# Layer norm's root by logarithm and exponential, and the heads' root polynomial as two quadratics

**Trace summary.** How to read it: one execution, slowest core, us unless ns; L and a number is a source line. 1 busy time by engine, 2 the same in 40 slices (tenths; PEclk the granted TensorE clock), 3 DMA queues, 4 the chain that set the end, 5 groups by cost and what they waited for, 6 DMA issues and landing times.

```text
span 613.2 us, 14464 instructions; the slowest of 8 cores (611.2 to 613.2 us)
## 1 busy us (share of the span) xinstructions
PE 537.0 (88%) x5113; PEld 355.9 (58%) x5122; DVE 477.4 (78%) x1262; ACT 433.9 (71%) x850; POOL 368.8 (60%) x471
## 2 busy tenths in 40 slices
PE   8777899889889988988987888988898899889886
PEld 4335575557556755755743645755665566557554
DVE  2578889888988888896346788898889888888962
ACT  1136877787787778776855558778777877787772
POOL 6258558656855865683032665685577559557750
PEclk9898999999999999999999989999999999999999
DMA  8601022031021120210301310130320221100000
GB/s 251 219 1 69 2 83 92 3 105 69 17 91 69 71 86 20 71 70 2 105 25 46 106 67 3 71 106 1 106 71 2 105 71 70 37 2 2 1 7 4
DMA packets 6407, 36.78 MB, mean 60 GB/s; under 512 B 704, under 2 KB 1216, under 8 KB 2880
## 3 DMA queue, kind: packets, MB, share of 16 engines
q1 hardware_dynamic: 6336, 35.86, 17.0%
HBM read 35.73 MB, written 0.13 MB: 58 GB/s over the span
## 4 chain that ended last, share of the span: by engine, by line
PE 48%; POOL 14%; DVE 14%; ACT 13%; issue 8%; POOLq 0%; ACTq 0%; DVEq 0%
PE tp L460 7%; PE pj L445 7%; POOL dense L1237 7%; PE sc L486 5%; PE pj L432 5%; PE mm L541 5%; POOL rot L1250 4%; ACT L736 4%; ACT pr L736 4%; PE mm L555 3%; DVE sums L1020 3%; DVE turned L997 3%; PE pv L518 2%; POOL rot L1259 2%; DVE prT L1042 2%
## 5 line engine op out<-in xcount | busy, mean ns | idle before, releaser
L1224 POOL TENSOR_TENSOR pr<-pr,rs 128x512 f32<-128x512 f32 x52 | 54.1, 1042 | 186.7 <-DVE rs L1034 186.7
L432 PE MATMUL pj<-attn_w,x_in 128*128 128x512 f32 x192 | 107.9, 650 | 47.4 <-DVE turned L997 27.1
L1250 POOL TENSOR_TENSOR rot<-turned 128x512 f32<-128x512 f32 x96 | 121.1, 1272 | 14.7 <-DVE turned L997 11.6
L997 DVE TENSOR_TENSOR turned<-pj,tabs 128x1024 f32<-128x1024 f32 x96 | 116.3, 1211 | 5.1 <-ACT sq L705 3.6
L1259 POOL TENSOR_TENSOR rot<-rot,rn 128x512 f32<-128x512 f32 x96 | 99.0, 1042 | 10.9 <-DVE rn L858 8.1
L1237 POOL COPY dense<-prT 32x256 f32<-32x256 f32 x208 | 81.8, 393 | 10.6 <-DVE prT L1042 1.0
L432 PEld LDWEIGHTS pj<-attn_w,x_in 128*128 128x128 f32 x192 | 29.5, 192 | 95.9 <-DVE turned L997 50.9
L705 ACT ACTIVATE sq<-pj 128x512 f32<-128x512 f32 x96 | 57.4, 598 | 26.2 <-PE pj L432 25.0
L748 ACT ACTIVATE dense<-prT 32x256 f32<-32x256 f32 x156 | 64.7, 415 | 6.4 <-DVE prT L1042 4.5
L728 ACT ACTIVATE kT<-tp 64x512 f32<-64x512 f32 x104 | 61.3, 589 | 7.4 <-PE tp L460 6.2
L460 PE MATMUL tp<-early_sb,rot 128*128 128x128 f32 x416 | 61.9, 276 | 4.9 <-POOL rot L1259 4.9
(11 more groups left out here) (158 smaller groups left out, 971.9 us busy)
## 6 DMA issues: line engine op xcount, KB each, us to landing
attn_w<-attn_w SPq DMA_DIRECT2D x26, 1024.0 KB, 6.0
ffn_w<-ffn_w SPq DMA_DIRECT2D x12, 533.0 KB, 3.8
late_sb<-late SPq DMA_DIRECT2D x1, 1131.5 KB, 9.1
late_sb<-late SPq DMA_DIRECT2D x1, 416.0 KB, 6.2
early_sb<-early SPq DMA_DIRECT2D x1, 193.0 KB, 3.1
early_sb<-early SPq DMA_DIRECT2D x1, 128.0 KB, 2.8
out<-out_sb SPq DMA_DIRECT2D x2, 64.0 KB, 1.6
```

What stands on the lines that cost most here:

```text
L432: pe.matmul(pj[j % 2][:, :], x, w_qk(layer)[:, j * 512:(j + 1) * 512], start=True, stop=True).then_inc(pj_filled, 1)
L997: dve.tensor_tensor(turned[:, j, :, :].rearrange("p k (h c) -> p k h c", c=DH), by_head(pj[j % 2][:, :]).unsqueeze(1).to_broadcast([128, 2 ...
L1250: pool.tensor_tensor(dst, by_cos, by_sin[:, :, ::-1, :], ALU.add).then_inc(added, 1)
```

**Timings so far.**

| what | value |
|---|---|
| time, median of 3 (range) | 614.52 us (614.37 to 615.95) |
| span of the profiled execution | 613.2 us (cores 611.2 to 613.2) |
| granted TensorE clock, mean of the cores | 0.992 to 0.997 |
| TensorE busy | 537.0 us, 88% |
| VectorE busy | 477.4 us, 78%, 1262 instructions |
| ScalarE busy | 433.9 us, 71%, 850 instructions |
| GpSimd busy | 368.8 us, 60% |
| chain that ended last, by engine | TensorE 48%, GpSimd 14%, VectorE 14%, ScalarE 13%, issue 8% |

**Computes.**

```python
def l2norm(t):                                  # one root for each head and token
    return t / jnp.maximum(jnp.linalg.norm(t, axis=-1, keepdims=True), 1e-12)

def attn_layer(x, Wqkv, qs, ksc, Wo):
    q, k, v = ...                               # 16 heads of 64
    q = l2norm(q) * qs
    k = l2norm(k) * ksc
    ...                                         # rotary, window of 32, softmax
    return out @ Wo

def ffn_layer(x, g, bln, W1, b1, W2, b2):
    mu = x.mean(-1, keepdims=True)
    var = ((x - mu) ** 2).mean(-1, keepdims=True)
    xn = (x - mu) / jnp.sqrt(var + 1e-05) * g + bln   # one root for each token
    hg = xn @ W1 + b1
    a, gate = jnp.split(hg, 2, -1)
    return a * jax.nn.gelu(gate, approximate=False) @ W2 + b2
```

**Change tried.** For the feed-forward norms, ScalarE computes ln(var x 2^-32) and then exp(-0.5 x that), which is 2^16 / sqrt(var); VectorE follows with one Newton round of two steps, and the constant factor is in a second spreading matrix. The other norms keep their six steps. ScalarE's table loads are written by hand: one set with both logarithm and exponential, and the set of gelu. The quartic of the heads' root becomes a product of two quadratics, so a root has eight steps instead of nine, of which two do not wait for the step just ahead of them.

```diff
+EXP_SET, GELU_SET = "natural_log_exp_and_others", "gelu_and_others"
+LN_STEPS, ROOT_STEPS, QK_STEPS = 2, 6, 8
-QUARTIC = (-5.145508540303612, 10.804835347675473, -11.99754891588518, 8.987042049548803)
-LN_STEPS, QK_STEPS = 6, 9
+QUADRATICS = (-4.242019997233308, 5.265411826272353), (-0.9034885430702934, 1.7068070544277125)
...
-                pe.wait_ge(rstd_steps, LN_STEPS * (NORM_AT[name] + 1))
-                pe.matmul(pv_spread, rstd[:, 0:1].to_broadcast([128, 128]), spreader, start=True,
-                          stop=True).then_inc(spread_done, 1)
+                pe.wait_ge(rstd_steps, STEPS_TO[NORM_AT[name] + 1])
+                pe.matmul(pv_spread, rstd[:, 0:1].to_broadcast([128, 128]),
+                          ln_spreader if name[0] == "ffn" else spreader, start=True, stop=True).then_inc(spread_done, 1)
...
+            act.preload_act_table_set(EXP_SET)
             square_both(0)
...
+            def gelu_tables(m):
+                act.preload_act_table_set(GELU_SET)
...
+            def exp_tables(m):
+                act.preload_act_table_set(EXP_SET)
...
+            def mid_log(m):
+                act.wait_ge(var_done, NORM_AT[("ffn", m)] + 1)
+                act.activation(log_var[:, :], pv_var, ACT.Ln, scale=LOG_ROOT_BY ** -2).then_inc(log_set, 1)
...
+            def mid_guess(m):
+                act.wait_ge(log_set, ffn_unit(m) + 1)
+                wait(act, spread_done, NORM_AT[("ffn", m)])
+                act.activation(rstd[:, :], log_var[:, :], ACT.Exp, scale=-0.5).then_inc(root_guessed, 1)
...
                 gelu(step - 3, 1)
                 gelu(step - 3, 2)
+                exp_tables(step - 3)
                 exps(step - 2, 0)
...
                 mid_squares(step - 2)
                 drain_qk(step - 1, 1)
+                mid_log(step - 2)
+                mid_guess(step - 2)
                 drain_qk(step - 1, 2)
                 take_v(step - 1, 0)
+                gelu_tables(step - 2)
                 gelu(step - 2, 0)
                 drain_qk(step - 1, 3)
...
-                dve.wait_ge(steps, QK_STEPS * r + i)
+                dve.wait_ge(steps, QK_STEPS * r + (i if i not in (5, 6) else i - 1))
...
                 elif i == 4:
-                    dve.tensor_scalar(u, t, QUARTIC[0], None, ALU.add).then_inc(steps, 1)
+                    add_mul(t, b0, t, u).then_inc(steps, 1)
                 elif i == 5:
-                    dve.tensor_tensor(u, u, t, ALU.mult).then_inc(steps, 1)
-                elif i < 8:
-                    horner(u, QUARTIC[i - 5], t, (u, gg)[i - 6]).then_inc(steps, 1)
+                    add_mul(t, b1, t, w).then_inc(steps, 1)
+                elif i == 6:
+                    add_mul(u, c0, y, v).then_inc(steps, 1)
                 else:
-                    horner(gg, QUARTIC[3], y, y).then_inc(steps, 1)
+                    add_mul(w, c1, v, y).then_inc(steps, 1)
...
             def mid_root(m, i):
-                norm_root_step(("ffn", m), i)
+
+                if i == 0:
+                    dve.wait_ge(root_guessed, ffn_unit(m) + 1)
+                    dve.scalar_tensor_tensor(out=nvt[:, :], in0=rstd[:, :], scalar=rstd[:, 0:1], in1=pv_var,
+                                             op0=ALU.mult, op1=ALU.mult).then_inc(rstd_steps, 1)
+                else:
+                    dve.wait_ge(rstd_steps, STEPS_TO[NORM_AT[("ffn", m)]] + 1)
+                    dve.scalar_tensor_tensor(out=rstd[:, :], in0=nvt[:, :], scalar=3.0 * LOG_ROOT_BY ** 2, in1=rstd[:, :],
+                                             op0=ALU.subtract, op1=ALU.mult).then_inc(rstd_steps, 1)
...
                 turn(step, 3)
                 mid_root(step - 1, 0)
                 mid_root(step - 1, 1)
-                mid_root(step - 1, 2)
-                mid_root(step - 1, 3)
-                mid_root(step - 1, 4)
-                mid_root(step - 1, 5)
                 mid_keep(step - 1)
```

More of the change, by code:

```diff
@@ L73 @@
 NORM_AT = {name: k for k, name in enumerate(NORMS)}
+LN_STEPS, ROOT_STEPS, QK_STEPS = 2, 6, 8
+STEPS_TO = [0]
+for _name in NORMS:
+    STEPS_TO.append(STEPS_TO[-1] + (LN_STEPS if _name[0] == "ffn" else ROOT_STEPS))
 LEAST_VAR = 1e-24 / D * 1e-5
 ROOT_BY = -256.0 / 3.0
+LOG_ROOT_BY = 2.0 ** 16
 NEWTON_LESS, CUBIC_LESS, CUBIC_MORE = 3.0, 40.0 / 3.0, 80.0
 QK_ROOT_BY = 3.6488199433015676
-QUARTIC = (-5.145508540303612, 10.804835347675473, -11.99754891588518, 8.987042049548803)
-LN_STEPS, QK_STEPS = 6, 9
+QUADRATICS = (-4.242019997233308, 5.265411826272353), (-0.9034885430702934, 1.7068070544277125)
 BOTH_STEPS = 8
@@ L132 @@
 LATE, LATE_COLS = layout([
-    ("a_wq", A_H), ("a_wk", A_H), ("a_wv", A_H), ("a_wo", D), ("ones", 128), ("tri", T + 128),
+    ("a_wq", A_H), ("a_wk", A_H), ("a_wv", A_H), ("a_wo", D), ("ones", 128), ("tri", T + 128), ("ln_spread", 128),
     ("mask", TILES * CTX), ("turn", TILES * 4 * DH), ("scales", LAYERS * 4 * DH),
@@ L174, in build @@
         a_wo, ones, tri = late_at("a_wo", A_H), late_at("ones", A_H), late_at("tri")
+        ln_spreader = late_at("ln_spread")
         mask = late_at("mask")
@@ L201, in build @@
         ssq = sb("ssq", [128, 2 * H])
-        rn_u = sb("rn_u", [128, 2 * H])
+        rn_t, rn_v = sb("rn_t", [128, 2 * H]), sb("rn_v", [128, 2 * H])
         rn = sb("rn", [128, 2 * H])
@@ L226, in build @@
         csq = sb("csq", [128, 128])
-        rstd = sb("rstd", [128, 1])
+        rstd, log_var, nvt = (sb(x, [128, 1]) for x in ("rstd", "log_var", "nvt"))
         xn = sb("xn", [128, 128])
@@ L255, in build @@
         mm = bank("mm")
-        rn_x, rn_g, rn_t = ([a[:, H * i:H * (i + 1)] for a in (tp[0], sc[0])] for i in range(3))
+        rn_x, rn_u, rn_w = ([a[:, H * i:H * (i + 1)] for a in (tp[0], sc[0])] for i in range(3))
         mm_y, mm_gates = mm[:, 384:512], mm[:, 0:H]
@@ L285, in build @@
                                                    sem("var_done"))
-        clamped = sem("clamped")
+        clamped, log_set, root_guessed = sem("clamped"), sem("log_set"), sem("root_guessed")
         rstd_steps, spread_done, xh_done, xn_done = (sem("rstd_steps"), sem("spread_done"), sem("xh_done"),
@@ L798, in mid_squares @@
             @for_units(FFN_UNITS)
+            def gelu_tables(m):
+                act.preload_act_table_set(GELU_SET)
+            @for_units(FFN_UNITS)
+            def exp_tables(m):
+                act.preload_act_table_set(EXP_SET)
+            @for_units(FFN_UNITS)
             def mid_squares(m):
                 square_centred(("ffn", m))
+            @for_units(FFN_UNITS)
+            def mid_log(m):
+                act.wait_ge(var_done, NORM_AT[("ffn", m)] + 1)
+                act.activation(log_var[:, :], pv_var, ACT.Ln, scale=LOG_ROOT_BY ** -2).then_inc(log_set, 1)
+            @for_units(FFN_UNITS)
+            def mid_guess(m):
+                act.wait_ge(log_set, ffn_unit(m) + 1)
+                wait(act, spread_done, NORM_AT[("ffn", m)])
+                act.activation(rstd[:, :], log_var[:, :], ACT.Exp, scale=-0.5).then_inc(root_guessed, 1)
             @for_units(ALL_UNITS)
@@ L855, in cubic_end, with add_mul @@
                 return dve.scalar_tensor_tensor(out=y, in0=p, scalar=CUBIC_MORE, in1=y, op0=ALU.add, op1=ALU.mult)
-            def horner(p, c, by, to):
+            def add_mul(p, c, by, to):
                 return dve.scalar_tensor_tensor(out=to, in0=p, scalar=c, in1=by, op0=ALU.add, op1=ALU.mult)
@@ L899, in norm_root_step @@
                     return
-                dve.wait_ge(rstd_steps, LN_STEPS * k + i)
+                dve.wait_ge(rstd_steps, STEPS_TO[k] + i)
                 if i in (1, 3):
@@ L912, in norm_root @@
             def norm_root(name):
-                for i in range(LN_STEPS):
+                for i in range(ROOT_STEPS):
                     norm_root_step(name, i)
@@ L960, in qk_root @@
                 steps = rn_steps[g]
-                x, gg, t = rn_x[g], rn_g[g], rn_t[g]
-                y, u = rn[:, H * g:H * (g + 1)], rn_u[:, H * g:H * (g + 1)]
+                x, u, w = rn_x[g], rn_u[g], rn_w[g]
+                y, t, v = (a[:, H * g:H * (g + 1)] for a in (rn, rn_t, rn_v))
+                (b0, c0), (b1, c1) = QUADRATICS
                 if i == 0:
@@ L976, in qk_root @@
                 elif i == 2:
-                    dve.tensor_tensor(gg, x, y, ALU.mult).then_inc(steps, 1)
+                    dve.tensor_tensor(u, x, y, ALU.mult).then_inc(steps, 1)
                 elif i == 3:
-                    dve.tensor_tensor(t, gg, y, ALU.mult).then_inc(steps, 1)
+                    dve.tensor_tensor(t, u, y, ALU.mult).then_inc(steps, 1)
                 elif i == 4:
-                    dve.tensor_scalar(u, t, QUARTIC[0], None, ALU.add).then_inc(steps, 1)
+                    add_mul(t, b0, t, u).then_inc(steps, 1)
                 elif i == 5:
-                    dve.tensor_tensor(u, u, t, ALU.mult).then_inc(steps, 1)
-                elif i < 8:
-                    horner(u, QUARTIC[i - 5], t, (u, gg)[i - 6]).then_inc(steps, 1)
```

(9 more changed lines are left out.)

**Effect.** Run time went up by 3.3%.

The changed kernel takes 635.52 us (635.12 to 636.44), against 614.97 us for the kernel before in the same measurement: a ratio of 1.0333, 95% interval 1.0318 to 1.0348. It is 20.6 us slower, and the forecast was 613.6, between 610.8 and 617.0. The profiled execution spans 633.3 us, and the cores' mean granted clock is 0.991 to 0.999, where it was 0.992 to 0.997, so the clock has no part in it.

The account below looks back on a forecast made before the run. It took steady units as a loop over TensorE, ScalarE, VectorE and GpSimd, with VectorE setting the pace at few points, one the layer norm's root. 614.5 + 0.4 - 1.0 - 0.3 = 613.6 us, between 610.8 and 617.0.

Parts of the forecast that it names:

- The number of steps and ScalarE's part: Layer norm's root: 0.21 us later in one unit, 0.18 earlier in the next, +0.4 us over twelve pairs of units.
- 0.3 us gained in the last unit: Last unit, where everything is in series: a gain of 0.3 us.
- these two terms: The norm's root over twelve pairs of units, +0.4 us, and the last unit's gain of 0.3 us.
- The two activations: Norm's logarithm and exponential on ScalarE: 0.25 us each with hand-over; they delay the query copy by up to 0.5 us.
- The table loads: On ScalarE: their number stays the same.
- The duration of the steps: VectorE: norm's two-product step 0.22 us, its last step 0.16; the heads' root loses one step of 0.2 us per half.
- The path of the heads' root: GpSimd waited for the heads' root only 8.1 us, mostly before transposes for which TensorE had other work; 1 us gained.
- The strongest way to a slower time: Logarithm held behind key copies in every unit, 0.2 us reaching the scores 24 times: about 618 us; slower overall had 0.23.

**Why the prediction was wrong.**

The main cause of the 20.6 us is where the operands lie. A unit has two roots of the heads, one for the keys and one for the queries (48 such halves in all). Each is computed on VectorE while GpSimd adds the two parts of the rotation, and GpSimd then multiplies by it. The new root has its intermediate `t` in SBUF and reads it twice in one step, and the new Newton round of the norm reads `nvt` and `rstd`, both in SBUF. Such a VectorE step did not finish until the GpSimd instruction under way had ended: steps of 0.17 us took up to 1.30. With the whole change in place but no such step (`nvt` in PSUM, and `t` computed twice, to SBUF and to PSUM), the kernel took 613.29 us; with them, 635.52. And the kernel before, with one small intermediate moved from PSUM to SBUF and its arithmetic untouched, went from 614.51 to 652.87. The Trainium skill states the rule for two inputs in "SBUF — State Buffer", section "Who interferes with whom": an instruction of VectorE with two SBUF inputs contends with a GpSimd instruction that reads SBUF, since its second input comes through a shared read interface, and one with at most one SBUF input, outside the two-port modes, does not. The trace agrees: 634 and 566 ns in the mean with both inputs in SBUF, 177 and 178 with one of them in PSUM. What the rule asks of the GpSimd instruction (that it reads SBUF) was not varied here.

Point by point:

- *The number of steps and ScalarE's part.* The forecast was that the norm's root would be 0.21 us later in one unit and 0.18 earlier in the next, +0.4 us in all, with 0.3 us gained in the last unit. With the norm's part alone and its intermediate in PSUM the root came 0.16 us later and 0.25 earlier in turns, and the kernel took 615.32 us, 0.7 above the kernel before in the same measurement (interval of the ratio 1.0001 to 1.0023), against the +0.1 of these two terms. The two activations took 171 and 203 ns without their hand-overs, where 250 each with hand-over was estimated. The table loads were to stay the same and went from 48 to 49, of 1.28 us. This mechanism was right, and its size off by about half a microsecond.
- *The duration of the steps.* This is the step that failed. The forecast took the last step of the norm at 0.16 us from a row whose instruction reads one input from PSUM (`rstd<-pv,rstd`), left the heads' steps at 0.2 each, and gave these prices to new instructions with both operands in SBUF. They measured 880 ns in the mean, and 0.64 to 1.30 us for the stalled ones of the heads. No term of the sum and no rival had such a stall. The full diff showed the place: `nvt`, `rn_t` and `rn_v` are new SBUF tensors, where the norm's intermediate and the heads' `t` of before were slices of PSUM banks.
- *The path of the heads' root.* The forecast counted 1 us of gain, since GpSimd waited for that root only 8.1 us in all. That number was also a warning: it waited in 31 of the 48 halves, so the root ended close to the additions' end, with no slack to take up a stall. In the changed kernel nearly every half waited 0.60 us, 29.0 us in all, 20.9 more than before. With the norm's intermediate in PSUM in both, taking the stall out of the two quadratics brought the kernel from 633.09 to 613.29 us: the heads' stall cost 19.8 us. Without it the two quadratics did bring what a shorter dependence can bring: 613.29 against 615.32 us with the quartic, 2.0 us, with the same number of steps but three that need not wait for the one ahead. The forecast had 1 us for eight steps; eight steps without the stall were not run.
- *The norm as the likelier place.* The strongest way to a slower time was said to be the logarithm waiting behind the key copies in every unit, at 618 us. Neither the place nor the size was that. The norm's stall was 17 us in sum, and taking it away alone brought 2.4 us, from 635.52 to 633.09; with the quartic back in place of the stalled heads' steps it was 2.6, from 617.87 to 615.32. TensorE's matmuls waited for that step only once, for 0.4 us. That the two differences agree shows that the two costs add: 19.8 + 2.4 = 22.2 us of stalls, less the 1.7 by which the change without them is below the 614.97 of the kernel before, give the 20.6. That 613.29 is so near the forecast of 613.6 is partly luck: the heads gained about 1 us more than was forecast, and the norm's part cost about 0.5 more.

Not settled is what a GpSimd instruction must do to hold VectorE up, and whether the output's place has a part in the stall of the `tensor_scalar` step, which has one tensor input, in the kernel before with its intermediate moved; no run varied these.

**What to carry to other kernels.**

When a diff moves a small intermediate between PSUM and SBUF, price the instructions that read it anew: look for a VectorE step whose tensor inputs both lie in SBUF, and for a `tensor_scalar` from SBUF to SBUF, while GpSimd is at work beside it. A 0.17 us step then costs up to a whole GpSimd instruction (1.27 us here), and where GpSimd waits for its result the two run in series. What that costs is set less by the length of the stall than by the steps that still follow it: with two of them GpSimd idled 0.60 us in each half, with four 1.01. The sign in a profile is a short operation whose mean is several times its shortest, with ends that follow GpSimd's by a constant few tens of nanoseconds; here, writing the intermediate to PSUM, even by computing it twice, took it away.

**What the runs showed of the hardware.**

- A `scalar_tensor_tensor` with both inputs in SBUF, 128x16, ended 38 to 45 ns after the GpSimd instruction that was running, and a 128x1 one 14 to 19 ns after. With no GpSimd instruction running such steps took their usual 159 to 183 ns. The two inputs may be one and the same tensor.
- A float `tensor_scalar` on 128x16 from SBUF to SBUF took 1034 ns in the mean beside GpSimd, with 47 of 48 long. From PSUM to SBUF the same step took 174 in the kernel with the quartic put back. The same section of the Trainium skill's "SBUF — State Buffer" says that `tensor_scalar` can enter a two-port mode, when its operands meet the conditions for it, and then can contend with GpSimd; the row agrees, though the mode itself is in no trace.
- Ten of these 47 long `tensor_scalar` steps began 35 to 50 ns before the end of one GpSimd addition, and stood through the whole of the next one too (1.30 us).
- It was VectorE that stood: GpSimd's additions took 1271 to 1274 ns in the mean and its multiplications 1042 to 1044 in the kernels before, after and with the norm's intermediate in PSUM. In all seven traces no addition took over 1292 ns and no multiplication over 1077.
